# A pre-norm attention and low-rank-weight layer on eight cores: side work of the seventh head pair put at other steps

## The edit

In the plan of pair 6 the second K norm moves from step 77 to 85, the Q norm from 105 to 107, the two steps of the bound from 109 and 113 to 111 and 115; eight of the fifteen units L move. Five of the six rotations move. The bias is written at step 125 in place of 123 in this pair. The other pairs' plans and tables are as they were.

```diff
 def plan_light(big):
     ...
     uses += [(32 * q + 5, "SEL", 0, ONE) for q in range(4)]
-    uses += [(53, "NK0", 0, ONE), (77, "NK1", 0, ONE), (105, "NQ", 0, ONE), (109, "BT", 0, ONE),
-             (113, "BB", 0, ONE)]
-    uses += [(n, "L", 0, ONE) for n in (13, 21, 29, 31, 45, 61, 85, 93, 95,
-                                        99, 107, 111, 115, 119, 123)]
+    uses += [(53, "NK0", 0, ONE), (85, "NK1", 0, ONE), (107, "NQ", 0, ONE), (111, "BT", 0, ONE),
+             (115, "BB", 0, ONE)]
+    uses += [(n, "L", 0, ONE) for n in (13, 21, 29, 31, 45, 61, 77, 94, 97,
+                                        105, 109, 113, 117, 120, 123)]
     ...
-                ROPES_LIGHT = {(0, 18): ("K", 0, 0), (1, 10): ("K", 1, 1), (1, 23): ("K", 2, 2),
-                               (2, 3): ("K", 3, 3), (2, 18): ("Q", 0, 4), (3, 2): ("Q", 1, 5)}
+                ROPES_LIGHT = {(0, 23): ("K", 0, 0), (1, 11): ("K", 1, 1), (1, 23): ("K", 2, 2),
+                               (2, 11): ("K", 3, 3), (2, 24): ("Q", 0, 4), (3, 4): ("Q", 1, 5)}
     ...
-                            if n == 123 and p < 7:
+                            if n == (125 if p == 6 else 123) and p < 7:
                                 v.wait_ge(brt_done, p + 1)
                                 q = (p + 1) % 2
                                 v.tensor_scalar(out=biasM[:, q:q + 1], in0=pmb[:, 2:3],
```

## The program it belongs to

```python
x = x + attn(layernorm(x))      # x: (4, 4096, 1024), 16 heads of 64
#   q, k = rope(q), rope(k); softmax(q k^T / 8) v; then Wo
h = layernorm(x)
for blk in range(3):            # qlora(x): x @ (w + lb la)^T + bias
    y = gelu(layernorm(qlora(h, 2 * blk)))
    h = qlora(y, 2 * blk + 1) + h
x = x + h
# w = (q / 7.5 - 1) * scale, one scale to 16 inputs
```

## Baseline

| what | value |
|---|---|
| time, median of 3 runs | 1656.59 us |
| lowest and highest of the 3 | 1624.79 and 1822.1 us |
| profiled execution: its own time | 1622.87 us |
| profiled execution: span of the slowest core | 1621.3 us |
| PE busy | 1562.4 us, 96% |
| ACT busy | 1422.7 us, 88% |
| DVE busy | 856.8 us, 53% |
| POOL busy | 201.6 us, 12% |
| exponentials (L1326) | x1024, 1089.7 us, 1117 ns each |
| stretch of the trace from 1020 to 1060 us: PE and ACT busy | 35.47 and 37.51 us of 40 |

### Its profile

One profiled execution on the slowest core, in us unless ns is written; L12 is line 12 of the kernel. 1 busy time (PEld: TensorE's weight loads), 2 busy tenths in 40 slices (PEclk: granted clock), 3 DMA queues, 4 the chain that ended last, 5 costly groups with the idle time before them and its releaser, 6 DMA issues.

```text
span 1621.3 us, 46503 instructions; the slowest of 8 cores (1613.9 to 1621.3 us)
## 1 busy us (share of the span) xinstructions
PE 1562.4 (96%) x18031; PEld 610.9 (38%) x18031; DVE 856.8 (53%) x1472; ACT 1422.7 (88%) x1466; POOL 201.6 (12%) x280
## 2 busy tenths in 40 slices
PE   3979999999999999999999999989999999999999
PEld 2642343233234324323432432222224445445444
DVE  5854645653664566366466455553537653453353
ACT  5969999999999999999999999999996775675670
POOL 0240000000000000000010000004400222013200
PEclk9999999999999999999999999999999999999999
DMA  9834323322333332233243243367312787239913
GB/s 262 253 68 77 78 60 80 93 64 64 86 84 61 73 88 62 57 81 88 45 103 75 51 93 84 71 179 256 135 63 92 135 179 140 68 90 202 224 57 156
DMA packets 79317, 173.40 MB, mean 107 GB/s; under 512 B 9984, under 2 KB 33920, under 8 KB 78080
## 3 DMA queue, kind: packets, MB, share of 16 engines
q1 hardware_dynamic: 48960, 113.53, 22.1%
q0 software_dynamic: 30144, 56.90, 21.4%
HBM read 146.54 MB, written 33.03 MB: 111 GB/s over the span
## 4 chain that ended last, share of the span: by engine, by line
PE 87%; ACT 2%; DMA 1%; issue 1%; DVE 1%; SPq 0%; DVEq 0%; ACTq 0%
PE ps_m L1164 19%; PE ps_m L1147 19%; PE ps_x L319 18%; PE ps_m L969 10%; PE ps_m L999 10%; PE ps_m L1175 6%; ACT pp L1326 2%; PE ps_m L1015 1%; PE ps_x L859 1%; PE ps_x L314 1%; DMA swb<-raw 1%; DMA prep<-sT_in 0%; SPq L369 0%; PE ps_x L403 0%; PE ps_m L1150 0%
## 5 line engine op out<-in xcount | busy, mean ns | idle before, releaser
L1326 ACT ACTIVATE pp<-ps_m,biasM 128x1024 bf16<-128x1024 f32 x1024 | 1089.7, 1117 | 12.1 <-PE ps_m L1150 9.5
L1147 PE MATMUL ps_m<-qb,kb 64*128 64x512 bf16 x1024 | 395.8, 387 | 11.4 <-ACT pp L1326 7.3
L1164 PE MATMUL ps_m<-pp,vb 128*32 128x512 bf16 x4096 | 398.5, 390 | 0.0
L1150 PE MATMUL ps_m<-qb,kb 64*128 64x512 bf16 x1024 | 397.1, 388 | 0.0
L1147 PEld LDWEIGHTS ps_m<-qb,kb 64*128 64x128 bf16 x1024 | 94.5, 92 | 385.7 <-issue 385.5
L319 PE MATMUL ps_x<-XT,wqk 128*32 128x512 bf16 x2688 | 219.3, 382 | 1.8 <-DVE raw L354 1.8
L1175 PE MATMUL ps_m<-pp,mats 128*32 128x512 bf16 x2048 | 199.9, 380 | 0.0
L1164 PEld LDWEIGHTS ps_m<-pp,vb 128*32 128x32 bf16 x4096 | 99.9, 93 | 218.0 <-issue 217.9
L969 PE MATMUL ps_m<-prep,vb 128*128 128x512 bf16 x768 | 171.0, 379 | 0.0
L354 DVE TENSOR_SCALAR raw<-ps_x,cols 128x512 bf16<-128x512 f32 x89 | 66.8, 750 | 183.5 <-PE ps_x L319 181.7
L1689 POOL DMA_DIRECT2D prep<-qwT_in x96 | 50.8, 530 | 811.3 <-DVE prep L1439 794.6
(11 more groups left out here) (153 smaller groups left out, 1680.5 us busy)
## 6 DMA issues: line engine op xcount, KB each, us to landing
prep<-sT_in SPq DMA_DIRECT2D x96, 256.0 KB
XT<-rows_in POOLq DMA_DIRECT2D x48, 512.0 KB, 8.7
xt<-x_in SPq DMA_DIRECT2D x32, 512.0 KB, 7.3
prep<-qwT_in POOLq DMA_DIRECT2D x96, 128.0 KB, 4.5
w_bf<-wout SPq DMA_DIRECT2D x48, 256.0 KB, 4.8
swb<-raw SPq DMA_DIRECT2D x168, 64.0 KB, 2.0
XT<-x_in SPq DMA_DIRECT2D x16, 512.0 KB, 6.5
x2scr<-XT SPq DMA_DIRECT2D x16, 512.0 KB, 2.9
```

The lines of the kernel that those rows point to most:

```text
L1147: t.matmul(ps_s[:, o0:o0 + 512], kb[0:64, k0:k0 + 128], qb_[0:64, q0:q0 + 512], start=True, stop=True, tile_position=(0, 0))
L1150: t.matmul(ps_s[:, o0 + 512:o0 + 1024], kb[64:128, k0:k0 + 128], qb_[64:128, q0:q0 + 512], start=True, stop=True, tile_position=(64, 0)).t ...
L1164: t.matmul(ps_o[32 * i:32 * i + 32, :], vb[:, v0 + 32 * i:v0 + 32 * i + 32], pp[:, h0:h0 + 512], start=(kt == 0), stop=(kt == 31), tile_po ...
L1326: s.activation(pp[:, (j % NPB) * 1024:(j % NPB) * 1024 + 1024], ps_s[:, (j % 2) * 1024:(j % 2) * 1024 + 1024], AF.Exp, bias=biasM[:, p % 2 ...
```

## Measured

Run time stayed within half a per cent, down by 0.27%.

| | before | after |
|---|---|---|
| time, median of 10 runs | 1625.03 us | 1619.91 us |
| profiled execution, its own time | 1622.87 us | 1619.14 us |
| span of the slowest core | 1621.3 us | 1617.6 us |
| spans of the 8 cores | 1613.9 to 1621.3 us | 1613.4 to 1617.6 us |
| PE, ACT and DVE busy | 1562.4, 1422.7, 856.8 us | 1558.6, 1422.0, 856.9 us |

The ratio is 0.9973, with a 95% interval of 0.9965 to 0.9982: 0.27% of 1625.03 us, or 4.4 us (2.9 to 5.7).

A forecast was written before the change was run, and what follows sets the result against it. The prediction took ScalarE's four stops in the seventh pair, 4.53 us, as all the change can give back there; less 0.5 us allowed, about 4 us off 1624.79 gives 1621 us, range 1612 to 1655.

The forecast's parts named there:

- The bound, four stops of 4.53 us: Seventh pair's attention: ScalarE's four stops, 0.83 + 1.09 + 1.95 + 0.66 us, are all the change can give back there.
- The path, transfer to VectorE to full bank to TensorE to ScalarE: Two stops: VectorE waits 4.19 and 3.20 us for half-swaps, evicts late, the bank stays full, TensorE waits.
- These waits should go: Rotations, now seven to fourteen steps after their group's second eviction, should no longer wait for half-swap transfers.
- The lead of 7 us: Rotations at least seven steps of 1.03 us after the eviction, against transfers that had landed 4 to 7 us after it.
- The knot at steps 93 to 105: Other two stops: units two steps apart, 4.05 us scale-load wait, late last rotation, TensorE standing 1.61 us before query norm.
- The allowance of 0.5 us at the pair's end: Loss allowed for units at 117, 120, 123 with six steps per load, and bias read by next pair's first exponential.
- the slower case: Bound's chain and later bias hold up ScalarE, moved rotations delay evictions: four stops of 1.95 us, 1628 us; over 2% slower 0.02.
- The sum of 4 us: Whole forecast gain: 4.53 - 0.5 = about 4 us of 1624.79 us, 0.25%.

The follow-up runs named there:

- the one with only the tail changed: Kernel before with only the change's part from step 93 on (units, Q norm, bound, bias, last rotation); front as before: 1620.63 us, ratio 0.9983.

## Looking back

### Why the prediction was right, and where it was off

The main cause: in the seventh pair VectorE stood in its in-order list waiting for transfers, and its late evictions stopped TensorE and then ScalarE, which sets the pace. They were the half-swaps of the first and fourth K group, the loads of the unit at step 99, and on some cores the last Q group's half-swap, issued just ahead of those loads. The change puts the work that reads these transfers later, or their issue earlier. With the two K half-swaps and the unit's loads left out and every step of VectorE and TensorE where it had been, no core waited for the last half-swap either, and the kernel took 0.9973 of the time before (0.9963 to 0.9983); the change took 0.9973 (0.9965 to 0.9982).

**The bound, four stops of 4.53 us: right in kind, too narrow in view.** The prediction took ScalarE's stops on the slowest core as all that could come back. That core's stops went to zero and its pair became 136.30 - 130.92 = 5.38 us shorter. So "all the change can give back" was 0.85 us too small even there: on all eight cores each stop made the pair longer by some 0.2 to 0.3 us beyond its idle time. And the metric is the slowest of eight, and the stops were 0.36 to 5.90 us by core. The four cores with 3.1 us and more were the four at 1620.0 us and more, and the largest loser, with 5.90 us, ended 0.1 us ahead of the one I had read.

**The path, transfer to VectorE to full bank to TensorE to ScalarE: right.** It shows in one row of TensorE's timeline on core 1 before, between the rotation that waited until 1018.35 us and ScalarE's stop of 1.09 us that ends at 1023.15 us:

```profile
1022.11 0.61 PE L319 MATMUL ps_x<-XT,wqk 128*32 128x512 bf16 x8 [0.94 <-DVE raw L354]
```

With only the rotations, the K norm and the unit up to step 92 moved, the kernel took 0.9987 of the time and the two early stops went on every core. With only the part from step 93 on, it took 0.9983 and the late ones went.

**"These waits should go": missed for one of them.** The prediction put the rotations at least seven steps, 7 us, behind the eviction that frees the swap. Five of the six rotations waited no longer. The last one, seven steps behind its eviction, waited 0.20 to 3.10 us on all eight cores. The lead of 7 us was set against transfers that had landed in 4 to 7 us on the one core read; on core 6 before, the last group's eviction had ended at 1045.07 us and its rotation started at 1052.74 us, 7.67 us later. It cost little: after a wait of 3.10 us ScalarE stopped for 0.21 and 0.37 us on that core, where before a wait of 2.68 us was followed by a stop of 1.18 us. The query norm now comes seven steps after the rotation begins, which fits. That wait, on core 5 after:

```profile
1052.15 0.69 DVE L385 TENSOR_TENSOR swb<-swb,rop 128x1024 bf16<-128x1024 bf16 x1 [3.10 <-DMA swb<-raw]
...
1053.52 0.69 DVE L394 TENSOR_TENSOR qb<-qb,swb 128x1024 bf16<-128x1024 bf16 x1
1054.30 0.69 DVE L397 TENSOR_TENSOR sqb<-qb 128x1024 bf16<-128x1024 bf16 x1
```

**The knot at steps 93 to 105: right, and one unit's loads made it.** The prediction named two things here, a 4.05 us wait for a scale load and a rotation that ended late. With the two loads of that one unit left out and nothing else moved, the kernel took 0.9985 of the time, and the late stops, up to 4.4 us in sum, were gone on all cores. The last rotation's wait for its swap went too, which I had taken for a matter of its own. It mattered: core 6 before did not wait for the unit's loads at all, and lost its 1.18 us behind the last rotation, by way of a reciprocal of 3.38 us that stood behind it in VectorE's list. VectorE's timeline there, and one row of TensorE's:

```profile
1044.32 0.75 DVE L354 TENSOR_SCALAR raw<-ps_x,cols 128x512 bf16<-128x512 f32 x1 [5.72 <-PE ps_x L319]
...
1052.74 0.69 DVE L385 TENSOR_TENSOR swb<-swb,rop 128x1024 bf16<-128x1024 bf16 x1 [2.68 <-DMA swb<-raw]
...
1057.14 3.38 DVE L1365 RECIPROCAL rec<-ps_x 128x128 f32<-128x128 f32 x4
...
1060.67 0.40 PE L319 MATMUL ps_x<-lb,prep 128*32 128x512 bf16 x4 [1.38 <-DVE rec L1365]
```

No run left out the last swap alone, so its own share stays unmeasured.

**The allowance of 0.5 us at the pair's end: not needed there.** The last units still waited up to 2.06 us for their loads, and the steps that make the score bound, now two steps nearer to the pair's end, held up no exponential on any core. The few tenths that are left, 0.37 and 0.58 us on two cores, come before it, behind the last rotation. They are all that came true of the slower case, in which a late bound and delayed evictions led to 1628 us. The sum of 4 us stands beside a measured 4.4 us, and that closeness is partly luck: the bound was too small, the allowance was not needed, and both were taken from one core, while the gain is the fall of the slowest of eight, core 1 before and core 3 after.

**What the prediction did not have is TensorE's clock.** On core 2 before, the unit at step 99, for whose scales VectorE waited 4.88 us, stopped ScalarE for 3.10 us, then for 1.09 us more while the clock was down, and for 0.18 us just after it had risen. The stretches of that core, with the length and PE's, PEld's, DVE's, ACT's and POOL's busy time, and then the granted clock, the DMA share and GB/s:

```profile
1055.00:1057.00 2.00, 0.74 (x10) 0.12 (x8) 1.56 (x3) 1.67 (x2) 0.51 (x1) 1.00 0.69 151
1057.00:1059.00 2.00, 0.49 (x4) 0.14 (x4) 1.84 (x3) 0.00 (x0) 0.02 (x1) 0.55 0.64 133
1059.00:1061.00 2.00, 2.00 (x16) 0.46 (x16) 2.00 (x4) 1.23 (x2) 0.00 (x0) 0.50 0.70 160
1061.00:1063.00 2.00, 1.93 (x18) 0.35 (x10) 1.84 (x3) 0.98 (x1) 0.00 (x0) 0.50 0.12 33
1063.00:1065.00 2.00, 2.00 (x20) 0.61 (x19) 1.51 (x5) 1.93 (x2) 0.03 (x1) 0.74 0.19 66
1065.00:1067.00 2.00, 2.00 (x23) 0.60 (x22) 1.32 (x5) 1.81 (x3) 0.50 (x1) 1.00 0.18 5
```

TensorE was busy for 1.23 of 4 us; the clock fell in the second half of these and then stood at 0.50, which is 1.2 GHz, and with TensorE busy all but 0.07 us ScalarE got only 1.23 and 0.98 us of work in 2 us. A matmul of the same line and shape took 0.60 us there and 0.39 us once the clock was back:

```profile
1063.46 0.60 PE L1150 MATMUL ps_m<-qb,kb 64*128 64x512 bf16 x1
...
1064.97 0.39 PE L1150 MATMUL ps_m<-qb,kb 64*128 64x512 bf16 x1
```

The Trainium skill, "TensorE: Matmul & The Clock Gate", section "What's actually happening", gives two states that one will see of this clock, 1.2 GHz when idle and 2.4 GHz when busy. By that, 0.55 and 0.74 are stretches that hold both, and the trace agrees: the stretch with 0.74 is 0.50 in its first us and 0.98 in its second.

Some of the 1.09 us is thus likely a second price of the first stop; how much, no run separates. Two of the same stretches after, on core 1, have the clock at 1.00 throughout, and no stop to cause it:

```profile
1057.00:1059.00 2.00, 1.81 (x20) 0.55 (x20) 1.75 (x4) 2.00 (x4) 0.53 (x1) 1.00 0.28 100
1059.00:1061.00 2.00, 1.80 (x20) 0.55 (x20) 1.51 (x5) 2.00 (x4) 0.00 (x0) 1.00 0.59 120
```

Still open is why that unit's load landed so late on some cores. With a 512 KB load that falls beside it moved 48 steps ahead, the largest wait for it in one trace was 1.55 us; in the three traces that have both loads and the old tail it was 4.88, 5.09 and 3.53 us, but the time, 0.9991 (0.9981 to 1.0001), does not settle it. The Trainium skill, "DMA: Bandwidth & Descriptors", section "Issuing engines are not separate DMA queues", says that transfers started by ScalarE, SyncE or GpSimd all end up interleaved on the same 16 DMA engines. By that rule a load issued from GpSimd's queue can delay SyncE's, and this trace agrees as far as it goes.

### What to carry to other kernels

An engine that works through a list in order turns each wait into lateness for all that stands behind it: put the step that reads a transfer late enough for a bad landing, not for the usual one, and count the slack to the next work that another engine needs. To price such a wait, leave out the transfer alone and keep every instruction where it is; its gain shows about what a reordering that removes the wait can bring (here 0.9973 for both). The transfer's load on the DMA engines goes with it, so look at which other waits went too. And where the metric is the slowest of several cores, read the stops of each of them before summing up.

### What the runs showed that I had not expected

A wait costs what exceeds the slack, and the slack is a constant of the plan. For the rotation at step 67, VectorE's wait and ScalarE's first stop near 1020 us were, on cores of the kernel before and of the one with only the tail changed:

| wait, us | 1.25 | 2.47 | 2.85 | 3.20 | 3.64 | 3.99 | 4.22 |
|---|---|---|---|---|---|---|---|
| stop, us | 0 | 0.36 | 0.74 | 1.09 | 1.53 | 1.88 | 2.11 |

Each stop is the wait less 2.11 us, and a wait shorter than that gives none. For the rotation at step 18 the slack was 3.37 us: waits of 4.00, 4.19 and 4.20 us gave stops of 0.64, 0.83 and 0.81 us, and waits of 3.1 to 3.2 us on five cores gave none. A microsecond of landing time thus parts a core that loses nothing from one that loses most of one.

The same four swap transfers, 64 KB each, kept the rotation at step 67 waiting 2.47 to 3.99 us on the eight cores of one execution; the wait for the one scale load at step 99 was 4.05 and 4.88 us on two cores and at most 1.03 us on the other six. The program and the shapes are the same on all.
